# A quantised conv and a mixture of experts on 8 cores: auxiliary work moved between ScalarE, GpSimd and VectorE, and the order of the steps

## The chip, the cores and the metric

The kernel runs on the 8 cores of one Trainium2 chip, each core on its own 4 of 32 images, with no exchange between cores. The time is the device time of the slowest core, in microseconds; the median of several runs is given.

## The reference

```python
# layer 0: x is (32, 64, 56, 56); weight (64, 64, 3, 3)
ws = max(mean(|w|), eps);  qw = clip(round(w / ws), -1, 1) * ws
amax = max(|x|) per channel over all 32 images;  xs = 127 / amax
qx = clip(round(x * xs), -128, 127) / xs
x = conv3x3(qx, qw) + bias
# layer 1
xn = group_norm(x, 32 groups) * gn_scale + gn_bias      # 2 channels a group
t = xn as tokens (C = 64)
probs = softmax(t @ Wg)                                 # 8 experts
gates = the top 2, renormalised
h = silu(t @ w1[e] + b1[e]) * (t @ w3[e] + b3[e])       # I = 128
routed = sum_e gates[e] * (h @ w2[e] + b2[e])
shared = silu(t @ sw1 + sb1) * (t @ sw3 + sb3) @ sw2 + sb2
out = x + routed + shared
```

## The kernel before, in words

An image lies as 128 partitions (two row parities by 64 channels) by 1568 positions, in 4 tiles of 392 (TN). Every core reads all 32 images for the per-channel maximum (VectorE's L770), then quantises its own, convolves image 0 and image 1, and normalises image 0. Until then TensorE mostly waits. After that it goes image by image, p = 0 to 3.

An image is 36 steps, one for each tile and each of 9 experts (the shared one first, for all 4 tiles: steps 0 to 3). A step k is: 8 "up" matmuls of 392 columns (L1291: weights in a high and a low part, for g and for u, for both halves of the tokens), the silu of g by ScalarE (L689, tile s), the product with u by VectorE (L1050, tile h; every fourth h lies in mstage), and the "down" matmuls in true fp32 (L1330, tile ye), which ScalarE evacuates with their bias (L701, tile yes). An expert's result is multiplied by its gates and added to acc: the products ("mix") are VectorE's for odd experts (L1074, prod) and GpSimd's for even ones (L534, pprod; in image 0 for every fourth), the adds are GpSimd's (L545). The mix of step k stands at step k + 4, in image 0 from FIRST_MIX on at a slower slope. TensorE's downs of steps k-3 and k-2 stand together at odd k ("pairs"); in image 0 before step 14 the down of step k-2 stands at each step k.

Three PSUM slots hold g and u: the up of g at step k waits for h of step k-2, the up of u for the silu of step k-1. The fourth bank pair, ye, is shared by the downs and the auxiliary matmuls.

Under the steps of image p the next image, n = p + 1, is prepared, at steps that tables at the top of the file fix (AT_..., and FIRST_... for what runs under image 0): statistics (L894) and their aggregate on VectorE, group mean by a matmul (L1209), deviation on VectorE (L909, L910), group variance by a matmul (L1215), rstd on GpSimd (L520), affine factors (L919, L920) and the normalised image xn (L936) on VectorE, the tokens' high part on ScalarE (L613, tiles toka and tokb, rounded to fp32r) and their low part on VectorE (L946, xn less the high part), the router matmuls at step 16 (L1225), which need every low part, the logits at step 18 (fp32, L1235), the top-2 chain of 12 small VectorE instructions on 98x256 elements (L965 to L998), tanh on ScalarE (L619), and 7 instructions for the gates (L1006 to L1024). The gates are transposed by TensorE at step 0 of their own image (L1246; for image 0 at step FIRST_GT, in two parts gt_hi and gt_lo of fp32r), copied by ScalarE (gT) and go through a DRAM tensor to be broadcast into amring. Image 0's own router chain runs under image 0. Images p + 2 are quantised by VectorE (L846) and rounded by ScalarE (L629), and convolved by TensorE at the end of images 0 and 1 (48 matmuls, L1156).

Each engine runs its instructions in the written order. VectorE's order in a step is: h, statistics, the small instructions of the step but the last, the mixes, the last small one, affine, xn, low parts, quantisation. ScalarE's is: silu, auxiliary copies, tanh, high parts, rounding, evacuations.

## Time and profile before

| | |
|---|---|
| median of 3 runs | 495.83 us (495.5 to 496.43) |
| profiled execution | 497.34 us; span of its slowest core (core 6) 495.8 us |
| spans of the 8 cores | 491.3 to 495.8 us, granted clock 0.992 to 0.998 |
| silu, L689, mean of 144 | 916 ns |
| evacuation, L701, mean of 108 | 588 ns |
| h, L1050, mean of 108 | 1031 ns |
| product on VectorE, L1074, mean of 57 | 591 ns |
| add on GpSimd, L545, mean of 70 | 1070 ns |
| one load of ScalarE's function table | 1283 ns |

The span is that of the slowest core from its first to its last instruction; the device time is longer by what lies around it. An engine's busy share is an average over the whole span: until about 115 us the core reads images and sets up, and only behind that do the steps run.

### The profile page before, as it was taken

How to read it: one execution, taken by the hardware profiler on the slowest of the kernel's cores; microseconds unless marked ns; L12 is line 12 of the kernel's file. 1: busy time of each engine (PE TensorE's matmuls, PEld its weight loads, DVE VectorE, ACT ScalarE, POOL GpSimd, SP SyncE). 2: the span in 40 equal slices, each digit the busy share in tenths (PEclk: the TensorE clock that was granted, in tenths of full speed). 3: DMA queues.
4: the chain of work that ended last, by engine and by line, in shares of the span. 5: the costliest groups of instructions: out<-in, count | busy, mean ns of one | idle time of the engine just before them, and what ended most of it. 6: DMA issues, size and time to landing. Idle time of an engine off the chain costs nothing.

```text
span 495.8 us, 8254 instructions; the slowest of 8 cores (491.3 to 495.8 us)
## 1 busy us (share of the span) xinstructions
PE 393.0 (79%) x2102; PEld 292.0 (59%) x2102; DVE 347.6 (70%) x466; ACT 260.5 (53%) x364; POOL 208.1 (42%) x206
## 2 busy tenths in 40 slices
PE   0000001998998999999989999999899999999994
PEld 0000001997765776696757776976577677667762
DVE  2578866947688699928786996176959955654555
ACT  0010000258567476636785766367666666666663
POOL 6000000050000268736357576154656674366664
PEclk9999999999999899999999999999999999999999
DMA  8999899650004708606614460084050508405420
GB/s 233 284 321 324 293 269 320 186 131 3 0 1 111 159 2 201 156 18 140 163 50 113 100 147 18 9 175 102 2 146 20 130 20 179 104 16 131 113 52 16
DMA packets 12844, 61.46 MB, mean 124 GB/s; under 512 B 2816, under 2 KB 5504, under 8 KB 10624
## 3 DMA queue, kind: packets, MB, share of 16 engines
q1 hardware_dynamic: 10992, 59.01, 45.1%
q10 hardware_dynamic: 1808, 1.93, 1.6%
q8 instruction: 19, 0.31, 0.3%
q14 instruction: 25, 0.20, 0.2%
HBM read 54.91 MB, written 3.61 MB: 118 GB/s over the span
## 4 chain that ended last, share of the span: by engine, by line
PE 69%; DMA 13%; DVE 8%; issue 5%; ACT 4%; POOL 0%; SPq 0%; POOLq 0%; DVEq 0%; ACTq 0%
PE slot L1291 39%; PE ye L1330 18%; DMA amring<-in_x 13%; PE slot L1156 6%; DVE amall L770 3%; PE ye L1259 2%; ACT s L689 2%; PE ye L1225 1%; DVE h L1050 1%; ACT tokb L613 1%; DVE mstage L1050 1%; DVE tokb L946 1%; ACT toka L613 1%; PE ye L1235 1%; DVE prod L1074 0%
## 5 line engine op out<-in xcount | busy, mean ns | idle before, releaser
L1291 PE MATMUL slot<-toka,mw 128*128 128x392 f32 x576 | 206.7, 359 | 7.2 <-DVE h L1050 3.9
L1291 PE MATMUL slot<-tokb,mw 128*128 128x392 f32 x576 | 197.1, 342 | 0.0
L1050 DVE SCALAR_TENSOR_TENSOR h<-slot,b_sb,s 128x784 f32<-128x784 f32 x108 | 111.3, 1031 | 94.0 <-ACT s L689 89.4
L689 ACT ACTIVATE s<-slot,b_sb 128x784 f32<-128x784 f32 x144 | 131.9, 916 | 55.4 <-PE slot L1291 53.7
L1291 PEld LDWEIGHTS slot<-toka,mw 128*128 128x128 f32 x576 | 108.7, 189 | 56.3 <-issue 52.0
L545 POOL TENSOR_TENSOR acc<-acc,prod 128x392 f32<-128x392 f32 x70 | 74.9, 1070 | 141.0 <-DVE prod L1074 139.4
L1291 PEld LDWEIGHTS slot<-tokb,mw 128*128 128x128 f32 x576 | 109.0, 189 | 0.0
L1330 PE MATMUL ye<-h,w_sb 128*64 128x392 f32 x432 | 87.6, 510 | 0.2 <-ACT yes L701 0.2
L701 ACT ACTIVATE yes<-ye,b_sb 128x392 f32<-128x392 f32 x108 | 63.4, 588 | 41.5 <-PE ye L1330 38.1
L770 DVE TENSOR_REDUCE amall<-amring 128x1 f32<-128x1568 f32 x28 | 49.6, 1784 | 19.9 <-DMA amring<-in_x 19.7
L545 POOL TENSOR_TENSOR acc<-acc,pprod 128x392 f32<-128x392 f32 x54 | 57.9, 1072 | 11.0 <-POOL pprod L534 11.0
L514 POOL TENSOR_TENSOR mw<-mstage,mw 128x256 fp32r<-128x256 f32 x9 | 6.3, 737 | 93.1 <-ACT mw L666 93.1
L1330 PEld LDWEIGHTS ye<-h,w_sb 128*64 128x64 f32 x432 | 24.3, 135 | 32.2 <-issue 32.2
L1259 PE MATMUL ye<-half_sb 128*128 128x128 f32 x68 | 10.8, 337 | 40.4 <-DVE amall L770 40.4
L1050 DVE SCALAR_TENSOR_TENSOR mstage<-slot,b_sb,s 128x784 f32<-128x784 f32 x36 | 37.1, 1030 | 7.6 <-ACT s L689 7.6
L534 POOL TENSOR_TENSOR pprod<-yes,amring 128x392 f32<-128x392 f32 x35 | 37.4, 1069 | 0.0
L1254 PE MATMUL ye<-wsum,half_sb 128*128 128x1 f32 x2 | 0.6, 346 | 44.2 <-DVE wsum L790 44.2
L1259 PEld LDWEIGHTS ye<-half_sb 128*128 128x128 f32 x68 | 10.6, 252 | 40.5 <-issue 40.5
L1074 DVE TENSOR_TENSOR prod<-yes,amring 128x392 f32<-128x392 f32 x57 | 33.3, 591 | 0.1
L629 ACT ACTIVATE q_own<-qtmp,magic_sb 128x784 fp32r<-128x784 f32 x6 | 5.6, 943 | 49.8 <-DVE qtmp L846 49.8
L1330 PE MATMUL ye<-mstage,w_sb 128*64 128x392 f32 x144 | 30.0, 494 | 0.0
L1254 PEld LDWEIGHTS ye<-wsum,half_sb 128*128 128x128 f32 x2 | 0.5, 309 | 44.2 <-issue 44.2
(111 smaller groups left out, 356.3 us busy)
## 6 DMA issues: line engine op xcount, KB each, us to landing
amring<-gates_d SPq DMA_DIRECT2D x32, 784.0 KB, 10.2
amring<-in_x SPq DMA_DIRECT2D x29, 784.0 KB, 8.6
out<-acc SPq DMA_DIRECT2D x16, 196.0 KB, 2.1
xin<-in_x SPq DMA_DIRECT2D x3, 784.0 KB, 6.7
q_oth<-q_own SPq DMA_DIRECT2D x6, 391.5 KB, 5.2
amring<-in_x SPq DMA_DIRECT2D x3, 392.0 KB, 6.2
mstage<-in_w ACTq DMA_DIRECT2D x1, 1152.0 KB, 7.8
amring<-in_x SPq DMA_DIRECT2D x2, 196.0 KB, 6.6
```

The lines of the kernel that those rows point to most:

```text
L534: pool.tensor_tensor(pprod[:], ye_sb[k % YE_RING][:], gb[t % 2][:, e - 1, :], ALU.mult).then_inc(mixed_p, 1)
L545: pool.tensor_tensor(acc[t][:], acc[t][:], product(p, k)[:], ALU.add).then_inc(acc_done, 1)
L613: act.activation(tok[par][a][half, part], x1[par][half, part], ACT.Identity, scale=gain[half, 0:1], bias=shift_sb[half, 0:1]).then_inc(th_ ...
L689: act.activation(s_sb[k % 2][:], g_slot(k)[:, :, 0:TN], ACT.Silu, bias=b13_sb[:, expert_of(k), 0:1]).then_inc(s_done, 1)
L701: act.activation(ye_sb[k % YE_RING][:], ye[k % 2][:, 0:TN], ACT.Identity, bias=b2_sb[:, expert_of(k):expert_of(k) + 1]).then_inc(ye_read, 1)
L770: dve.tensor_reduce(amall[:, 0, i * AM_RING + j + 1:i * AM_RING + j + 2], amring[:, j, :], AX.X, ALU.max, apply_absolute_value=True).then_ ...
L1050: dve.scalar_tensor_tensor(h_sb[k % H_RING][:], u_slot(k)[:, :, 0:TN], b13_sb[:, expert_of(k), 1:2], s_sb[k % 2][:], ALU.add, ALU.mult).th ...
L1074: dve.tensor_tensor(product(p, k)[:], ye_sb[k % YE_RING][:], gb[t % 2][:, e - 1, :], ALU.mult).then_inc(mixed_v, 1)
L1156: ins = pe.matmul(conv_out[t], cw[:, k, hl, dx].rearrange("p a c -> p (a c)"), (q_own, q_oth)[k][n % 2][:, t * TR:(t + 1) * TR, dx:dx + W] ...
L1259: pe.matmul(ye[0][:, 0:P], half_sb[:], half_sb[:], start=True, stop=True)
L1291: ins = pe.matmul(out[:, a, 0:TN], mw[:, expert_of(k), w, part, :], tok[par][a][:, tokens(k)], start=start, stop=not start)
L1330: ins = pe.matmul(ye[k % 2][a * C:(a + 1) * C, 0:TN], w2_sb[:, expert_of(k), :], h_sb[k % H_RING][:, a, :], start=True, stop=True)
```

## The change

Eleven things change together.

- The downs stand in pairs at odd steps from step 0 of image 0 on, at the end of the step, behind the auxiliary matmuls; all auxiliary matmuls write the second ye bank.
- For images 1 to 3, xn is written by ScalarE (xn_all, two halves) and not by VectorE.
- The deviation is two ScalarE instructions (Square, Identity) and not two of VectorE.
- For images 1 to 3 the affine factors are three GpSimd instructions and not two of VectorE.
- For images 1 to 3, two products of the top-2 chain and three instructions of the gates go from VectorE to GpSimd, between its products and adds.
- The gates are transposed in one fp32 part; the cast, the subtraction and the rounded identity go.
- Statistics and mean of images 2 and 3 come earlier, high parts stand at 6 and 10, low parts at 9, 11, 13 and 15.
- Under image 0: high parts at 8 and 12, xn at 10 and 14, low parts at 11 and 15, two each.
- Image 0's gates are transposed at step 10 and not 12; its mixes start at 16 and not 17.
- The two quantisations stand at 17 and 19.
- The top-2 chain and the gates of images 1 to 3 end at step 26 and not 31.

```diff
-BATCH_FROM = 14
-AT_STATS, AT_AGGR, AT_MEAN, AT_DEV, AT_VAR, AT_RSTD, AT_AFFINE, AT_APPLY = (0, 1, 1, 2), 3, 4, 5, 6, 6, 8, (9, 11)
-AT_HIGH, AT_LOW = (10, 10, 12, 12), (11, 13, 13, 15)
-AT_QUANT, AT_ROUND, AT_ROUTE, AT_LOGITS = (17, 17), (18, 20), 16, 18
-AT_TOP, AT_TANH = (19, 19, 19, 21, 21, 21, 23, 23, 23, 25, 25, 25), 24
-AT_GATES = 27, 27, 27, 29, 29, 29, 31
+AT_STATS, AT_AGGR, AT_MEAN, AT_VAR, AT_RSTD = (-1, -1, -1, 0), 1, 2, 4, 5
+AT_HIGH, AT_XN, AT_LOW = (6, 6, 10, 10), (8, 12), (9, 11, 13, 15)
+AT_QUANT, AT_ROUND, AT_ROUTE, AT_LOGITS = (17, 19), (18, 20), 16, 18
+AT_TOP, AT_TANH = (19, 19, 20, 21, 21, 21, 23, 23, 23, 24, 25, 25), 24
+AT_GATES = 25, 25, 26, 26, 26
+TOP_ON_POOL, GATES_ON_POOL = (2, 9), (2, 3, 4)
 FIRST_ROUTE, FIRST_LOGITS = 3, 4
-FIRST_TOP, FIRST_TANH, FIRST_GATES, FIRST_GT = (5, 5, 5, 6, 6, 6, 7, 7, 8, 8, 8, 9), 8, (9, 9, 10, 10, 10, 11, 11), 12
-FIRST_STATS, FIRST_AGGR, FIRST_MEAN, FIRST_DEV, FIRST_VAR, FIRST_AFFINE, FIRST_APPLY = (3, 3, 4, 4), 5, 6, 7, 8, 10, (11, 12)
-FIRST_HIGH, FIRST_LOW = (11, 11, 12, 12), (12, 13, 14, 15)
-FIRST_SHARED, FIRST_MIX = 12, 17
+FIRST_TOP, FIRST_TANH, FIRST_GATES, FIRST_GT = (5, 5, 5, 5, 6, 7, 7, 7, 7, 7, 8, 8), 8, (9, 9, 9, 9, 9), 10
+FIRST_STATS, FIRST_AGGR, FIRST_MEAN, FIRST_VAR = (3, 3, 3, 3), 3, 5, 6
+FIRST_HIGH, FIRST_XN, FIRST_LOW = (8, 8, 12, 12), (10, 14), (11, 11, 15, 15)
+FIRST_SHARED, FIRST_MIX = 12, 16
 EARLY_TOKENS = 2
 XH = len(AT_QUANT)
 SHIFTS = 4
-NH = len(AT_APPLY)
+NH = len(AT_XN)
...
-    return sum(at < (p, k) for at in AUX_AT.values())
+    return sum(at <= (p, k) for at in AUX_AT.values())
...
-def batched(p, k):
-    return p > 0 or k >= BATCH_FROM
 def downs(p, k):
-    if not batched(p, k):
-        return [(p, k - 2)] if k >= 2 else []
     if k % 2 == 0:
         return []
-    return [(p, m) if m >= 0 else (p - 1, m + STEPS) for m in (k - 3, k - 2)]
+    return [(p, m) if m >= 0 else (p - 1, m + STEPS) for m in (k - 3, k - 2) if p or m >= 0]
...
+def by_pool(n, j, table):
+    return n > 0 and j in table
...
-            p, k = AUX_AT[n, what]
-            return ye[1 if p < 0 else (k + 1) % 2]
+            return ye[1]
...
+        def times_rev(engine, n, j):
+            after(engine, n, 2 if j == 2 else 8)
+            engine.tensor_tensor(eq[:], eq[:], rev_b, ALU.mult).then_inc(top_link, 1)
+        def gate_values(engine, n, j):
+            if j == 2:
+                after(engine, n, 13)
+                engine.tensor_tensor(gt[:], oh1[:], over_e(p1), ALU.mult).then_inc(top_link, 1)
+            if j == 3:
+                engine.tensor_tensor(gr[:], oh2[:], over_e(p2), ALU.mult).then_inc(top_link, 1)
+            if j == 4:
+                after(engine, n, 15)
+                engine.tensor_tensor(gt[:], gt[:], gr[:], ALU.add).then_inc(gates_done, 1)
...
+            def affine(n):
+                pool.wait_ge(rstd_done, n + 1)
+                pool.wait_ge(th_done, tok_parts(n - 1, TILES, 1))
+                pool.wait_ge(xn_done, xn_parts(n - 1, TILES))
+                pool.tensor_tensor(gain[:], rstd[:], gns_sb[:], ALU.mult).then_inc(gain_done, 1)
+                pool.wait_ge(gain_done, 2 * n - 1)
+                pool.tensor_tensor(shift_sb[:], ngmean[:], gain[:], ALU.mult).then_inc(gain_done, 1)
+                pool.wait_ge(gain_done, 2 * n)
+                pool.tensor_tensor(shift_sb[:], shift_sb[:], gnb_sb[:], ALU.add).then_inc(affine_done, 1)
             pool.wait_ge(consts, N_CONST)
             std(0)
             std(1)
+            affine(1)
...
+            def small(n, first, last):
+                if n > 1 and first <= AT_RSTD < last:
+                    std(n)
+                    affine(n)
+                for j in TOP_ON_POOL:
+                    if first <= AT_TOP[j] < last:
+                        times_rev(pool, n, j)
+                for j in GATES_ON_POOL:
+                    if first <= AT_GATES[j] < last:
+                        gate_values(pool, n, j)
...
             def body(p, prep):
-                for k in range(STEPS + LAG):
-                    if k >= LAG and on_pool(p, k - LAG):
-                        gate(p, k - LAG)
-                    if k >= LAG + TILES and not in_tail(p, k - LAG):
-                        add(p, k - LAG)
-                    if p and prep and k == AT_RSTD:
-                        std(p + 1)
+                at = 0
+                for k in range(TILES, STEPS):
+                    if prep:
+                        small(p + 1, at, mix_at(p, k))
+                    at = mix_at(p, k)
+                    if on_pool(p, k):
+                        gate(p, k)
+                    if not in_tail(p, k):
+                        add(p, k)
...
+                act.wait_ge(aux_read, aux_use(n, "mean") + 1)
+                act.activation(dev_sq[:], mv[:, 0:1], ACT.Square, bias=ngmean[:, 0:1]).then_inc(sq_done, 1)
+                act.wait_ge(sq_done, n + 1)
+                act.activation(dev2[:], dev_sq[:], ACT.Identity, bias=mv[:, 1:2]).then_inc(dev_done, 1)
...
+            def xn_all(n, par, j):
+                part = slice(j * POS // NH, (j + 1) * POS // NH)
+                act.wait_ge(affine_done, n + 1)
+                if j == 0:
+                    act.wait_ge(tl_done, tok_parts(n - 1, TILES, 1))
+                    if n == 1:
+                        act.wait_ge(q_done, XH * 2)
+                act.activation(xn[:, part], x1[par][:, part], ACT.Identity,
+                               scale=gain[:, 0:1], bias=shift_sb[:, 0:1]).then_inc(xn_done, 1)
...
-            def deviation(n):
-                dve.wait_ge(mean_done, n + 1)
-                dve.wait_ge(aux_read, aux_use(n, "mean") + 1)
-                gn(n, 0, dve.tensor_tensor(dev[:], mv[:, 0:1], ngmean[:], ALU.add))
-                dve.scalar_tensor_tensor(dev2[:], dev[:], dev[:, 0:1], mv[:, 1:2], ALU.mult, ALU.add
-                                         ).then_inc(dev_done, 1)
-            def affine(n):
-                if n:
-                    dve.wait_ge(th_done, tok_parts(n - 1, TILES, 1))
-                dve.wait_ge(rstd_done, n + 1)
-                gn(n, 1, dve.tensor_tensor(gain[:], rstd[:], gns_sb[:], ALU.mult))
+            def first_affine():
...
+                for t in range(TILES):
+                    if prep and at_stats[t] < 0:
+                        stats(n, npar, t)
...
-                    pe.wait_ge(ye_read, STEPS * p + k - 2)
+                last = STEPS * p + k // 2 * 2 - 3
+                if p >= 0 and last >= 0:
+                    pe.wait_ge(ye_read, last + 1)
...
-                    for m, part in enumerate((gt_hi, gt_lo)):
-                        ins = pe.matmul(aux(n, "gates")[0:GRP * E, b * RB:(b + 1) * RB],
-                                        part[:, b * GRP:(b + 1) * GRP, :].rearrange("p g e -> p (g e)"), ident_r[:],
-                                        start=(m == 0), stop=(m == 1))
+                    ins = pe.matmul(aux(n, "gates")[0:GRP * E, b * RB:(b + 1) * RB],
+                                    gt[:, b * GRP:(b + 1) * GRP, :].rearrange("p g e -> p (g e)"), ident_sb[:],
+                                    start=True, stop=True)
...
-                pe.wait_ge(aux_read, aux_before(*at))
+                if k % 2:
+                    pe.wait_ge(aux_read, aux_before(*at))
...
-                    for q, m in downs(p, k):
-                        down(q, m, (p, k))
...
                     if prep and k == AT_LOGITS:
                         logits(n)
+                    for q, m in downs(p, k):
+                        down(q, m, (p, k))
```

## Rows read from the trace of the kernel before

**Rows 1.** The page: busy time and share of TensorE, and its granted clock in 40 slices.
```profile
PE 393.0 (79%) x2102; PEld 292.0 (59%) x2102; DVE 347.6 (70%) x466; ACT 260.5 (53%) x364; POOL 208.1 (42%) x206
...
PEclk9999999999999899999999999999999999999999
```

**Rows 2.** The chain that ended last, in order of time: start us, us, what.
```profile
141.90 1.64 PE slot L1291 x8
144.34 1.64 PE slot L1291 x8
...
220.89 1.41 PE slot L1291 x8
...
317.70 1.42 PE slot L1291 x8
...
404.96 1.61 PE slot L1291 x8
...
441.85 3.07 PE slot L1291 x16
...
446.39 3.09 PE slot L1291 x16
```

**Rows 3.** The same chain in image 1: steps 10, 18, 20 and 24 begin.
```profile
244.54 0.93 PE slot L1291 x4
...
267.01 1.62 PE slot L1291 x8
...
272.25 3.10 PE slot L1291 x16
...
281.38 3.09 PE slot L1291 x16
```

**Rows 4.** Timeline of TensorE: start us, us, instruction, idle before it and releaser.
```profile
109.09 0.35 PE L1215 MATMUL ye<-dev,group_sb 128*128 128x1 f32 x2 [0.31 <-DVE dev L910]
...
152.32 0.44 PE L1291 MATMUL slot<-toka,mw 128*128 128x392 f32 x1
...
162.10 0.42 PE L1225 MATMUL ye<-toka,wg_r 128*128 128x392 f32 x1 [1.80 <-DVE tokb L946]
...
168.15 0.44 PE L1291 MATMUL slot<-toka,mw 128*128 128x392 f32 x1
...
259.91 0.41 PE L1291 MATMUL slot<-toka,mw 128*128 128x392 f32 x1 [1.04 <-DVE h L1050]
...
262.45 0.42 PE L1225 MATMUL ye<-toka,wg_r 128*128 128x392 f32 x1 [0.88 <-DVE tokb L946]
```

**Rows 5.** Timeline of VectorE in image 1, steps 12 to 15.
```profile
250.58 1.50 DVE L936 TENSOR_SCALAR xn<-x,gain,shift_sb 128x784 f32<-128x784 f32 x1
...
257.01 1.69 DVE L946 TENSOR_TENSOR toka<-xn,toka 64x784 fp32r<-64x784 f32 x1
```

**Rows 6.** Groups of instructions, shapes apart: xcount, busy us, mean ns, idle before.
```profile
L514 POOL TENSOR_TENSOR mw<-mstage,mw 128x256 fp32r<-128x256 f32 x9 | 6.3, 737 | 93.1 <-ACT mw L666 93.1
L613 ACT ACTIVATE toka<-x,shift_sb,gain 64x784 fp32r<-64x784 f32 x6 | 6.2, 1036 | 0.0
...
L1235 PE MATMUL ye<-fold_sb,lgT 128*98 128x64 f32 x32 | 3.4, 250 | 0.0
...
L971 DVE TENSOR_TENSOR eq<-eq,rev_sb 98x256 f32<-98x256 f32 x4 | 3.1, 776 | 0.4
```

**Rows 7.** Timeline of VectorE in image 1, steps 19 to 22.
```profile
274.51 0.43 DVE L971 TENSOR_TENSOR eq<-eq,rev_sb 98x256 f32<-98x256 f32 x1
...
277.22 0.41 DVE L974 TENSOR_REDUCE mx<-eq 98x32 f32<-98x256 f32 x1
277.73 1.13 DVE L977 TENSOR_TENSOR oh<-eq,mx 98x256 f32<-98x256 f32 x1
...
280.02 1.02 DVE L1050 SCALAR_TENSOR_TENSOR h<-slot,b_sb,s 128x784 f32<-128x784 f32 x1
```

**Rows 8.** Timeline of GpSimd in the same stretch.
```profile
281.72 1.04 POOL L545 TENSOR_TENSOR acc<-acc,prod 128x392 f32<-128x392 f32 x1 [1.91 <-DVE prod L1074]
```

More of the change, by code:

```diff
@@ L290, in conv_moe @@
         gr = sb("gr", [RB, 2 * BLK, E])
-        gt_hi = sb("gt_hi", [RB, 2 * BLK, E], F32R)
-        gt_lo = sb("gt_lo", [RB, 2 * BLK, E], F32R)
         gT = sb("gT", [GRP * E, TN])
@@ L741, in body @@
                             t_high(n, npar, i // 2, i % 2)
+                    for j in range(NH):
+                        if prep and at_xn[j] == k:
+                            xn_all(n, npar, j)
                     if ahead and k in AT_ROUND:
                         x_round(p + 2, AT_ROUND.index(k))
-                    if batched(p, k):
-                        for q, m in downs(p, k):
-                            expert_out(q, m)
+                    for q, m in downs(p, k):
+                        expert_out(q, m)
                 if not prep:
@@ L1030, in _ @@
             aggregate(0)
-            deviation(0)
-            affine(0)
-            apply(0, 0, 0)
+            first_affine()
+            first_apply(0)
             for a in range(2):
@@ L1113, in body @@
                         small(n, k, False)
-                    if prep and k == (AT_DEV if p else FIRST_DEV):
-                        deviation(n)
                     if p == 0:
@@ L1127, in body @@
                         small(n, k, True)
-                    if prep and k == (AT_AFFINE if p else FIRST_AFFINE):
-                        affine(n)
-                    for j in range(NH):
-                        if prep and at_apply[j] == k:
-                            apply(n, npar, j)
                     for i in range(2 * NH):
@@ L1338, in body @@
                     up_u(p, k, par, prep)
-                    for q, m in downs(p, k):
-                        down(q, m, (p, k))
                     if p == 0 and k == FIRST_ROUTE:
@@ L1354, in body @@
                         logits(n)
+                    for q, m in downs(p, k):
+                        down(q, m, (p, k))
                 if ahead:
```

102 lines of the change are left out of this document (39 added, 63 removed).

## The prediction

> **What bounds the kernel now.** I read the page first: TensorE's matmuls are busy 79% of the span, VectorE 70%, ScalarE 53%, GpSimd 42%, and the granted clock stands at 9 tenths or more in nearly every slice [rows 1]. So TensorE bounds the second part of the span, and the question is only where it waits. Then I read the chain of work in order of time [rows 2]. In image 3, which prepares nothing, a pair of steps (16 up matmuls and two steps' down matmuls) takes 446.39 - 441.85 = 4.54 us, with no gap. I call 4.55 us the ideal pair; 18 pairs are 81.9 us. In image 0, before step 14, where each step does its own down, one step takes 144.34 - 141.90 = 2.44 us [rows 2], 2.44 - 4.55/2 = 0.165 us over the paired rate.
>
> Image 1 lasts 317.70 - 220.89 = 96.8 us and image 2 lasts 87.3 [rows 2]. Image 1 holds a conv of 9.0 us. Against 81.9 us that leaves 5.9 and 5.4 us: needed extra matmuls and waits. The chain shows where: from step 10 to step 18 of image 1 there are 267.01 - 244.54 = 22.5 us for four pairs (18.2 us) [rows 3], an excess of 4.3, and image 2 repeats it. TensorE's timeline shows two waits in it, 1.04 us for VectorE's h and 0.88 us for the low part tokb ahead of the router matmuls [rows 4]. VectorE's timeline says why h is late: beside xn (1.50 us) and a low part (1.69) it has its two h of 1.03 in each pair [rows 5]. In image 0 steps 14 to 17 take 168.15 - 152.32 = 15.8 us where two pairs and the router (8 matmuls, 1.4 us) would take 10.55; the router alone waits 1.80 us for tokb [rows 4].
>
> **The change, part by part.**
>
> *Pairs from image 0's first step.* Steps 0 to 13 hold 12 downs: 12 x 0.165 = -2.0 us. But the down of step 0 no longer fills the time ahead of step 3, whose up waits for tile 3's tokens. The step before it already waits for tile 2's. Tile 3's low parts follow one h later, and step 3 comes a down (1.0) earlier: +0.6.
>
> *Gates in fp32.* 32 short matmuls of gt_hi and gt_lo become 16 fp32 ones, and VectorE's cast and subtraction ahead of them go. The nearest row is the logits' fp32 matmuls of the same kind with 64 columns where the gates have 98 [rows 6]. The pair of steps 18 and 19 that holds the logits is 272.25 - 267.01 = 5.24 us [rows 3], 0.69 over ideal. Taken as 0.43 for columns and 0.27 for changing the matmul's kind, 98 columns make 0.92. Now the gates cost 8 x 98 columns, 0.33 us at the rate of the up matmuls (1.43 us for 8 of 392). So +0.6 us an image, on the chain, in each of four; below by 0 if the kinds cost nothing to change, +0.9 if each matmul waits for its weights. I put 0.5 in image 0.
>
> *Normalised image to ScalarE.* VectorE loses two xn of 0.67 to 1.50 us an image [rows 5]; ScalarE gains two passes over 784 elements with two operands per partition. Its row of that shape is the high part's, 1036 ns [rows 6]. In a pair ScalarE has two silus (0.92) and two evacuations (0.59), 3.0 of 4.55 us, so an xn in a pair without high parts is covered. A pair with two high parts holds 5.1 us: the second silu comes 1.5 us late, h behind it, and the up of the next pair's second half just misses it, which costs about 0.24. That is so now too, at steps 10 and 12; now it is 6 and 10.
>
> *Low parts at 9, 11, 13, 15.* In steps 12 to 15 VectorE keeps two h, one product and one low part in a pair: 1.03 x 2 + 0.55 + 1.1 to 1.7 = 3.7 to 4.3 of 4.55 us. So both waits of images 1 and 2 go. Steps 10 to 17 of image 1 become 18.2 + router 1.6 + 0.24 = 20.05, from 22.5: -2.4; image 2: -2.1. Between -1 and -2.5, as the last low part at step 15 has only about 0.3 us of cover.
>
> *Deviation to ScalarE, affine to GpSimd.* Off the chain in images 1 to 3: mean now comes at step 2, and the high parts at 6. In the head TensorE waits 0.31 us for dev [rows 4], behind two VectorE instructions. ScalarE's two follow its own copy: -0.3 (0 if they take 0.3 us more).
>
> *What else moves.* The statistics of images 2 and 3 stand ahead of the first h of an image, behind a conv of 9 us, while VectorE waits. Mean and router matmuls come ahead of the downs of their step, and the second down waits for their copy by ScalarE (0.2 to 0.5 us), under the first down's 0.7. No DMA is added or removed, and SP's queue keeps its order. Each of these I cost at 0; if the conv did not cover the statistics, 1.7 us an image.
>
> *Image 0, steps 8 to 17.* Here I see two new waits. High parts stand at 8, so silu 9 and h 9 come 1.5 us late, and all five gate instructions stand behind h 9. Silu 9 ends about 5.1 us after step 8 starts, h 9 at 6.1, the gates (two of 0.18, three of 0.42 with gaps) at 7.8; TensorE wants them at 4.55 + 1.54 + 0.24 = 6.3: +1.5 us. Behind TensorE there, all up matmuls queue. And both low parts of the second half stand at 15 behind h 15 and the shared product. With xn in the way of silu 15, h 15 ends 4.97 us after step 14 starts, the product at 5.5, two low parts of 0.97 at 7.44; the router's place is 4.55 + 1.54 = 6.1: a wait of 1.4 in place of now 1.80 and the slow pairs ahead of it. Steps 14 to 17: 9.1 + 0.24 + 1.45 + 1.4 = 12.2 from 15.8: -3.6. Steps 0 to 13: -2.0 + 0.6 + 0.5 + 1.5 + 0.2 for the high parts at 8 and 12, +0.8. The gates' loads land in time: the copy of the gates comes some 16 us ahead of the first product that needs them.
>
> *Products to GpSimd.* Two of the top-2 chain (the first has a mean of 776 ns on VectorE [rows 6]) and three of the gates move. GpSimd's price: its 128x256 row, 737 ns [rows 6]. GpSimd is idle 1.91 us in a pair [rows 8], so each of these is covered by itself. The chain through it is not. The product of step 20 comes behind GpSimd's add of that step (1.03): 277.6 + 0.7 = 278.3 in the times of image 1, against 277.22 for VectorE's next instruction now [rows 7]; behind that, a two-input instruction waits out GpSimd's next one, as oh does now at 1.13 us [rows 7]. h of step 22 started at 280.02 and must end by 281.38, when the next pair starts [rows 3, 7]. It has 0.3 us of room and I find it 0.8 late: +0.5 an image, and +0.2 where the quantisation stands at 19. In steps 18 to 35 of image 0 VectorE is the fuller one; it loses about 4 us of work and gains these waits: -0.3.
>
> The Trainium skill (GPSIMD Engine Reference, Elementwise — side-by-side cycle accounting) says that VectorE is about twice as fast as GpSimd at two-input elementwise work and should keep it. By that rule all five products go the wrong way: each would lose what it took on VectorE once more, 5 x 0.43 x 3 = 6.5 us if all of it lay on the chain, and the time would be near 498; that is the outcome that rival 3 reaches by another way. The row agrees on the speed, 737 ns against an undisturbed 430 on VectorE, but the 776 of the same product in the mean holds VectorE's waits for GpSimd [rows 6, 7], which a product on GpSimd does not pay, so I price by the rows.
>
> **The sum.** Head -0.3; image 0 +0.8 - 3.6 - 0.3 = -3.1; image 1 -2.4 + 0.6 + 0.7 = -1.1; image 2 -2.1 + 0.6 + 0.5 + 0.2 = -0.8; image 3 +0.6 for its gates. Together -4.7 us. The profiled execution took 497.3 us (span 495.8), 1.5 over the median of the runs; I take the difference from the median: 495.83 - 4.7 = 491.1, and predict 491.
>
> **Rivals.**
> 1. *The two new waits of image 0 are not there and the hand-overs are covered* (silu 9 gets in ahead, the lock falls the other way): -1.5 - 1.0 - 1.7 more: 487. For it: all three rest on sums of small orders, each within 1.5 us. Chance 0.22.
> 2. *VectorE stays late at 12 to 15.* More GpSimd work holds two-input instructions back, each low part takes its 1.69 us [rows 5], and the router waits as now: 2.0 + 1.5 are not won: 494.6 to 495.5. Against it: nothing moved to GpSimd runs in those steps. Chance 0.13.
> 3. *Slower: VectorE waits for GpSimd twice in each top-2 chain*, at 21 and 25, each time for an add, the product and the next product (1.03 + 0.74 + 1.03), less 0.7 of room: 2.1 us, twice in three images, 12.6 in place of my 1.7: 502. It decides from 1.2 us a hand-over on (5.7 us more in six). For it: h 22 has only 0.3 us of room. Against: the second hand-over has a lighter pair behind it. Chance 0.12.
> 4. *A table load at each Square*: 1.3 us each way on ScalarE by the one load in the page, 8 in all, 3 to 8 us on the chain: 496 to 499. Chance 0.03.
>
> The forecast case, 489 to 494, has 0.50. The range 486.5 to 495.2 leaves out the slower cases and the ends. A change of 0.2% (1.0 us) is about what can be told from none. Faster: 0.50 + 0.22 + 0.04 of rival 2 = 0.76; same 0.10; slower 0.14.
>
> **What would show it.** Right: steps 14 to 17 of image 0 near 12 us; no wait for h or tokb at 12 to 17 of images 1 and 2, and four pairs there near 20 us; the first pair of images 1 to 3 near 5.4 us; a wait for the gates at step 10 of image 0; a small one for h at 24. Wrong: gaps on TensorE of over 1 us at steps 22 to 27 in each image, a longer GpSimd queue into image 1's start, a second table load.

## The result and the profile after

The changed kernel takes 498.05 us in the median of six runs, beside 495.75 us for the kernel before on the same chips. Two of the six were in a slow state with a lower clock (510.14 and 531.56 us), and every ratio here is of fast runs alone, with its 95% interval in brackets. The ratio is 1.0039 (1.0024 to 1.0054): 0.4% slower, 1.9 us, where 491 us and a gain had been forecast. The profiled execution took 497.84 us, its span 496.3 us on core 1.

The page, with the rows that answer to [rows 1]: busy time and share of each engine, and the granted clock in 40 slices.

```profile
PE 392.4 (79%) x2102; PEld 291.9 (59%) x2102; DVE 328.7 (66%) x423; ACT 266.0 (54%) x377; POOL 219.1 (44%) x230
...
PEclk9999999999989999999999999999999999999998
```

VectorE lost 18.9 us of work and 43 instructions, GpSimd and ScalarE gained 11.0 and 5.5 us, and TensorE's work is what it was. The busy shares show a relieved VectorE, and no gain. The time is in the steps. From the starts of the matmuls I took the time of each step on all 8 cores of the profiled execution, and give medians over the cores:

| stretch | before | after | difference | predicted |
|---|---|---|---|---|
| image 0, steps 0 to 13 | 37.4 | 39.1 | +1.7 | +0.8 |
| image 0, steps 14 to 17 | 15.8 | 12.3 | -3.55 | -3.6 |
| image 0, steps 18 to 35 | 52.7 | 56.3 | +3.6 | -0.3 |
| image 1 | 96.8 | 95.9 | -0.95 | -1.1 |
| image 2 | 87.4 | 87.5 | +0.1 | -0.8 |
| image 3 | 90.9 | 91.6 | +0.65 | +0.6 |

These add up to +1.6 us; the head gives back 0.3. The sum is too small by some tenths, because in the first two rows the cores fall into two groups that a median hides (see the clock, below): from the first up matmul to the last instruction the slowest core took 381.3 us before and 383.3 after, +2.1. Of the 6.6 us between forecast (-4.7) and result (+1.9), 3.9 lie in one row, the second half of image 0.

TensorE's timeline of that part (columns as in [rows 4]), with the gates at step 10 ahead of it:

```profile
143.01 1.03 PE L1256 MATMUL ye<-ident_sb,gt 98*64 98x98 f32 x8 [1.78 <-DVE gt L410]
...
152.92 0.44 PE L1301 MATMUL slot<-toka,mw 128*128 128x392 f32 x1
...
160.67 0.42 PE L1236 MATMUL ye<-toka,wg_r 128*128 128x392 f32 x1 [1.22 <-DVE tokb L985]
...
165.18 0.44 PE L1301 MATMUL slot<-toka,mw 128*128 128x392 f32 x1
...
180.77 0.42 PE L1301 MATMUL slot<-toka,mw 128*128 128x392 f32 x1 [0.59 <-DVE h L1063]
...
192.74 0.41 PE L1301 MATMUL slot<-toka,mw 128*128 128x392 f32 x1 [2.39 <-DVE h L1063]
...
200.30 0.42 PE L1301 MATMUL slot<-toka,mw 128*128 128x392 f32 x1 [1.28 <-DVE h L1063]
```

Steps 14 to 17 are the rows at 152.92 and 165.18: 12.26 us, 12.2 predicted. The three rows at the end are steps 24, 28 and 31, each waiting for an h of VectorE: 4.3 us together. The kernel before waits for h at two places of this stretch, 1.5 us (its core 6):

```profile
188.23 0.42 PE L1291 MATMUL slot<-toka,mw 128*128 128x392 f32 x1 [0.72 <-DVE h L1050]
...
202.72 0.42 PE L1291 MATMUL slot<-toka,mw 128*128 128x392 f32 x1 [0.80 <-DVE h L1050]
```

What made the wait of 2.39 us at step 28 stands in VectorE's timeline (same columns):

```profile
184.08 0.41 DVE L1017 TENSOR_TENSOR eq<-lg,m 98x256 f32<-98x256 f32 x1
184.42 1.97 DVE L1063 SCALAR_TENSOR_TENSOR h<-slot,b_sb,s 128x784 f32<-128x784 f32 x2
188.40 0.42 DVE L1022 TENSOR_REDUCE mx<-eq 98x32 f32<-98x256 f32 x1 [2.02 <-POOL eq L400]
...
191.57 1.02 DVE L1063 SCALAR_TENSOR_TENSOR h<-slot,b_sb,s 128x784 f32<-128x784 f32 x1
...
195.87 2.01 DVE L1087 TENSOR_TENSOR prod<-yes,amring 128x392 f32<-128x392 f32 x1
197.81 1.40 DVE L1087 TENSOR_TENSOR prod<-mstage,amring 128x392 f32<-128x392 f32 x1
199.13 1.02 DVE L1063 SCALAR_TENSOR_TENSOR h<-slot,b_sb,s 128x784 f32<-128x784 f32 x1
```

and in GpSimd's, same columns:

```profile
184.37 1.02 POOL L576 TENSOR_TENSOR acc<-acc,prod 128x392 f32<-128x392 f32 x1 [0.73 <-DVE prod L1087]
185.35 1.02 POOL L565 TENSOR_TENSOR pprod<-yes,amring 128x392 f32<-128x392 f32 x1
186.58 1.03 POOL L576 TENSOR_TENSOR acc<-acc,pprod 128x392 f32<-128x392 f32 x1 [0.20 <-POOL pprod L565]
187.56 0.74 POOL L400 TENSOR_TENSOR eq<-eq,rev_sb 98x256 f32<-98x256 f32 x1
...
194.39 0.63 POOL L405 TENSOR_TENSOR gt<-oh,p 98x256 f32<-98x256 f32 x1
194.98 0.63 POOL L407 TENSOR_TENSOR gr<-oh,p 98x256 f32<-98x256 f32 x1
195.76 0.73 POOL L410 TENSOR_TENSOR gt<-gt,gr 98x256 f32<-98x256 f32 x1
196.44 1.02 POOL L565 TENSOR_TENSOR pprod<-yes,amring 128x392 f32<-128x392 f32 x1
```

VectorE writes eq by 184.49. The product that it hands over takes 0.74 us, but stands behind an add, a product and an add of 1.02 us each, and starts at 187.56. VectorE has done its two h by 186.39 and then holds at mx, with the h of step 26 behind it in its queue: that h starts 5.2 us after the one before ends. The second stall is of another kind: at 195.87 VectorE's two-input products take 2.01 and 1.40 us. The last of GpSimd's gate instructions and the product behind it run beside the first, GpSimd's next add beside the second. So h of step 29 starts only at 199.13, which TensorE at 200.30 waited for.

The totals by waits (engine and tile, what it waited for: us in total, times, longest us):

```profile
PE slot L1301 <- DVE h L1063: 6.0, 7, 2.4
...
DVE mx L1022 <- POOL eq L400: 4.1, 3, 2.0
...
DVE mx L1002 <- POOL eq L400: 1.9, 3, 1.1
PE ye L1256 <- DVE gt L410: 1.8, 1, 1.8
```

VectorE waits for both of GpSimd's products in all three images, 6.0 us in all. In image 1 both stalls lie on the chain that ended last. In order of time, with the columns of [rows 2]:

```profile
245.73 3.07 PE slot L1301 x16
...
265.62 1.62 PE slot L1301 x8
...
276.01 0.75 POOL eq L400
276.85 0.43 DVE mx L1002
277.38 0.66 DVE oh L1005
...
279.18 1.03 DVE h L1063
280.35 3.11 PE slot L1301 x16
...
285.86 0.74 POOL eq L400
286.70 0.43 DVE mx L1022
```

The first two rows are steps 10 and 18 of image 1: 19.9 us for four pairs, where [rows 3] had 22.5 and 20.05 was predicted. Further on GpSimd stands in the chain twice. The first product ends at 276.76; the prediction had 278.3, and this image runs 1.4 us ahead of that, so 276.9. Call steps k and k + 1 pair k: pair 22 of image 1 takes 5.03 us and pair 26 5.15, where before had 4.56 in both.

The groups of the moved work (columns of [rows 6]):

```profile
L676 ACT ACTIVATE xn<-x,shift_sb,gain 128x784 f32<-128x784 f32 x6 | 6.3, 1052 | 0.0
...
L1256 PE MATMUL ye<-ident_sb,gt 98*64 98x98 f32 x32 | 3.7, 260 | 1.8 <-DVE gt L410 1.8
...
L400 POOL TENSOR_TENSOR eq<-eq,rev_sb 98x256 f32<-98x256 f32 x6 | 4.4, 738 | 0.0
```

The prices of the instructions were right: 1052 ns beside an estimate of 1036, 738 ns beside 737. The queues that they went into were not.

One more loss is not in any timeline row by itself. At step 10 of image 0 TensorE waits 1.78 us for the gates (1.5 predicted). Behind it, core 1 shows this (window, us, busy us of TensorE, weight loads, VectorE, ScalarE and GpSimd, granted clock, DMA share, GB/s):

```profile
143.00:147.00 4.00, 3.99 (x18) 3.32 (x20) 0.81 (x1) 2.34 (x3) 0.00 (x0) 0.57 0.11 25
```

and core 6, behind a wait of the same length, this:

```profile
140.00:144.00 4.00, 3.67 (x24) 2.54 (x24) 1.45 (x3) 2.50 (x4) 0.00 (x0) 1.00 0.13 29
```

A granted clock of 0.57 is mostly the lower level, 1.2 GHz. On cores 1 to 4 step 11 takes 4.39 to 4.68 us, on cores 0, 5, 6 and 7 3.09: 1.3 to 1.6 us more, and the slowest core is among those that pay.

The kernel before pays the same at another place. Its router waits 1.80 us at step 16 [rows 4], and behind that wait pair 16 takes 8.0 us on cores 0 and 3 and 9.5 on the other six. Core 6, one of the six, and core 0 there:

```profile
162.00:166.00 4.00, 3.90 (x14) 3.93 (x15) 1.02 (x1) 0.74 (x2) 0.00 (x0) 0.63 0.98 210
```

```profile
159.80:163.80 4.00, 3.90 (x22) 3.28 (x24) 1.30 (x2) 1.41 (x2) 0.00 (x0) 1.00 1.03 220
```

After the change pair 16, with a wait of 1.22 us, takes 7.4 us on all cores. So the dip of the clock moved from step 16 to step 10, and the slowest core of either kernel pays it once. On cores that never pay, steps 0 to 13 cost +1.0 and steps 14 to 17 give back 2.0.

### The profile page after: what moved, and what is told of

Same layout as the page of the kernel before. It is cut to its first block, busy times and chain, and to the rows that moved or that the text cites. A ratio compares the mean times of both kernels' runs of the same rounds, so it can differ in the third digit from the quotient of the medians.

```text
span 496.3 us, 8169 instructions; the slowest of 8 cores (492.1 to 496.3 us)
## 1 busy us (share of the span) xinstructions
PE 392.4 (79%) x2102; PEld 291.9 (59%) x2102; DVE 328.7 (66%) x423; ACT 266.0 (54%) x377; POOL 219.1 (44%) x230
## 4 chain that ended last, share of the span: by engine, by line
PE 66%; DMA 13%; DVE 9%; issue 6%; ACT 3%; POOL 1%; DVEq 0%; POOLq 0%; SPq 0%; ACTq 0%
PE slot L1301 37%; PE ye L1341 17%; DMA amring<-in_x 13%; PE slot L1166 7%; DVE amall L831 3%; PE ye L1269 2%; ACT s L751 2%; DVE h L1063 2%; PE ye L1236 1%; DVE prod L1087 1%; PE ye L1256 1%; DVE tokb L985 1%; POOL eq L400 1%; PE ye L1246 1%; ACT tokb L663 0%
## 5 line engine op out<-in xcount | busy, mean ns | idle before, releaser
L533 POOL TENSOR_TENSOR mw<-mstage,mw 128x256 fp32r<-128x256 f32 x9 | 6.4, 742 | 91.6 <-ACT mw L728 91.6
L1269 PE MATMUL ye<-half_sb 128*128 128x128 f32 x68 | 9.8, 317 | 40.1 <-DVE amall L831 40.1
L1087 DVE TENSOR_TENSOR prod<-yes,amring 128x392 f32<-128x392 f32 x57 | 38.8, 688 | 0.2
L565 POOL TENSOR_TENSOR pprod<-yes,amring 128x392 f32<-128x392 f32 x35 | 36.4, 1040 | 0.0
```

The source lines that it names most:

```text
L533: pool.tensor_tensor(mw[:, e, :, 1, :], mstage[:, e], mw[:, e, :, 0, :].bitcast(F32), ALU.subtract).then_inc(mw_low, 1)
L565: pool.tensor_tensor(pprod[:], ye_sb[k % YE_RING][:], gb[t % 2][:, e - 1, :], ALU.mult).then_inc(mixed_p, 1)
L1087: dve.tensor_tensor(product(p, k)[:], ye_sb[k % YE_RING][:], gb[t % 2][:, e - 1, :], ALU.mult).then_inc(mixed_v, 1)
L1269: pe.matmul(ye[0][:, 0:P], half_sb[:], half_sb[:], start=True, stop=True)
```

## The experiments

**Which hand-over costs.** Three kernels take products back from GpSimd to VectorE, at the same steps. The first takes both top-2 products back and leaves the gates:

```diff
-TOP_ON_POOL, GATES_ON_POOL = (2, 9), (2, 3, 4)
+TOP_ON_POOL, GATES_ON_POOL = (), (2, 3, 4)
```

> The two products of the top-2 chain back on VectorE in all images, the three gate instructions left on GpSimd. Theory A: the product at step 24 of image 0 stood on GpSimd behind an add, a product and an add of 1.03 us each, and VectorE idled 2.0 us for it; without it the wait of 2.39 us at step 28 falls below 0.5, that of 1.28 at step 30 (GpSimd's three gate instructions, then two products of VectorE at 2.0 and 1.4 us) stays; images 1 and 2 win back 0.5 and 0.2 at step 24. Time 495.3 to 496. Theory B: no change within 1 us of 498.

Measured: 494.32 us, ratio to the kernel before 0.9965 (0.9953 to 0.9978). VectorE's timeline at the place of the stall:

```profile
184.32 0.41 DVE L400 TENSOR_TENSOR eq<-eq,rev_sb 98x256 f32<-98x256 f32 x1
...
185.60 0.40 DVE L1022 TENSOR_REDUCE mx<-eq 98x32 f32<-98x256 f32 x1
...
189.38 1.02 DVE L1063 SCALAR_TENSOR_TENSOR h<-slot,b_sb,s 128x784 f32<-128x784 f32 x1
```

The product costs VectorE 0.41 us and mx follows at once; h of step 26 starts 3.7 us after the h before it ends, not 5.2. Pairs 22 and 26 of image 0 go from 5.83 and 7.03 to 5.17 and 5.87, those of images 1 and 2 to 4.55. Together 3.9 us come back: 1.9 in image 0, 1.2 and 0.8 in images 1 and 2. These two products alone turn the change from a gain into a loss. But the wait at step 28 did not fall below 0.5 us as expected: pair 26 stays 1.3 over an ideal pair, and so something else is late there too.

The second leaves the top-2 products on GpSimd and takes the gates back:

```diff
-TOP_ON_POOL, GATES_ON_POOL = (2, 9), (2, 3, 4)
+TOP_ON_POOL, GATES_ON_POOL = (2, 9), ()
```

> The three gate instructions back on VectorE in all images, the two top-2 products left on GpSimd. Theory A: the wait at step 28 of image 0 (2.39 us) stays, that at step 30 (1.28) goes, and so do the 0.6 us that steps 26 and 27 take over a pair in images 1 and 2: 495.5 to 496.5. Theory B: VectorE's queue is longer by three instructions, the wait at 28 or 30 grows: 498 to 500.

Measured: 500.2 us, 1.0082 (1.0065 to 1.0100), slower than the change itself: the rival of the expectation. The third takes all five back:

```diff
-TOP_ON_POOL, GATES_ON_POOL = (2, 9), (2, 3, 4)
+TOP_ON_POOL, GATES_ON_POOL = (), ()
```

> All five products back on VectorE in all images; all else of the change stays. Theory A: the waits of image 0 at 28 and 30 and the excess at 23 and 27 of images 1 and 2 go: 3.5 us in image 0 and 1 us in each of the others, 492.5 to 494, faster than the kernel before. Theory B: 497 to 500.

Measured: 494.95 us, 0.9983 (0.9970 to 0.9996), short of the 492.5 to 494 expected. In the step medians, against the first of the three, it wins 0.5 us in image 0, where VectorE's products ran beside the gates' on GpSimd, and loses 1.0 in images 1 and 2 together: there no instruction of VectorE waits for the gates. So both groups go to the same engine, in the same queue, and in images 1 and 2 one pays and the other costs. Steps 18 to 35 of image 0 take 53.95 us here, still 1.3 more than before, with nothing of the chain on GpSimd.

**Where it costs by image.** Only image 1's chain (it runs under image 0) goes back to VectorE:

```diff
 def by_pool(n, j, table):
-    return n > 0 and j in table
+    return n > 1 and j in table
...
-                    if first <= AT_TOP[j] < last:
+                    if n > 1 and first <= AT_TOP[j] < last:
...
-                    if first <= AT_GATES[j] < last:
+                    if n > 1 and first <= AT_GATES[j] < last:
```

> The change with all five GpSimd products of image 1's router chain, which run under image 0's steps, back on VectorE; images 2 and 3 keep them on GpSimd. From the runs that put both groups back in all images: image 0's steps 20 to 31 fall from 33.0 to 31.3 us (the waits at 22 and 26 shrink by 0.7 and 1.2, that at 30 moves to 28), images 1 and 2 stay as in the change, with 0.5 and 0.2 at 22 and 0.6 at 26. So the hand-over under image 0 is about half of the 4 us: ratio 0.998 to 1.002 against 1.004. If image 0 were the whole of it, the ratio would be 0.996 or less.

Measured: 497.56 us beside 497.57, 1.000 (0.9988 to 1.0012). The change stands at 1.0039 and the kernel with all of it on VectorE at 0.9983, so by ratio 0.39 of these 0.56% went with the chain under image 0. The step medians say the same: steps 18 to 35 of image 0 give back 2.3 us, of 3.3 that all three images give back with everything on VectorE. Some 70% of the loss, and not the half expected, stands under image 0.

**Distance or engine?** If GpSimd's slower instruction costs, it costs wherever it stands; if the stall is one of order, moving the readers away must remove it with both products still on GpSimd. Only the steps of the tables change, by one or two, those of the gates too:

```diff
-AT_TOP, AT_TANH = (19, 19, 20, 21, 21, 21, 23, 23, 23, 24, 25, 25), 24
-AT_GATES = 25, 25, 26, 26, 26
+AT_TOP, AT_TANH = (19, 19, 20, 22, 22, 22, 23, 23, 23, 24, 27, 27), 24
+AT_GATES = 27, 27, 28, 28, 28
```

> The change with both top-2 products still on GpSimd, but VectorE's next instruction one step further away: 22 and not 21 behind the product of step 20, 27 and not 25 behind that of step 24, and the gates two steps later. Theory: what costs is the distance, not GpSimd's work: with two to three steps the excess of image 1 at 22 (0.48) and 26 (0.60) goes below 0.15, image 0's at 26 (2.5 us over a pair) falls to 1.3 or less; ratio to before 0.995 to 1.000 against 1.004. Rival: GpSimd's work itself, through the port that it shares with VectorE, costs: the excess only moves, ratio 1.002 to 1.006.

Measured: 493.99 us beside 497.62, 0.9934 (0.9917 to 0.9952). The waits, with no line left in which VectorE waits for eq:

```profile
PE ye L1256 <- DVE gt L410: 1.8, 1, 1.8
...
PE slot L1301 <- DVE mstage L1063: 1.1, 1, 1.1
...
PE slot L1301 <- DVE h L1063: 0.6, 2, 0.4
```

TensorE's wait for h falls from 6.0 to 0.6 us (for every fourth h, in mstage, it rises from 0.2 to 1.1), and in images 1 and 2 all pairs from 20 to 32 take 4.54 or 4.55 us. The same five products run on GpSimd, beside the same work of VectorE. In images 1 and 2 it is the distance to the reader. In image 0 the pairs from 18 on are 3.3 us shorter than in the change and 1.4 shorter than with the top-2 products on VectorE. There the two moves are not separated: pair 30 falls from 6.02 to 4.63, and in the change that pair waited behind the gates' instructions, which also stand later here.

**The gates' wait and the clock.** Two kernels remove the wait at step 10 in different ways, both with the top-2 products on VectorE. One puts the transposes one step later:

```diff
-FIRST_TOP, FIRST_TANH, FIRST_GATES, FIRST_GT = (5, 5, 5, 5, 6, 7, 7, 7, 7, 7, 8, 8), 8, (9, 9, 9, 9, 9), 10
+FIRST_TOP, FIRST_TANH, FIRST_GATES, FIRST_GT = (5, 5, 5, 5, 6, 7, 7, 7, 7, 7, 8, 8), 8, (9, 9, 9, 9, 9), 11
```

> Both top-2 products on VectorE (as in the run that put them back), and image 0's gates transposed at step 11 and not 10. Theory: TensorE's wait of 1.78 us at step 10 is for the gates behind a late h 9, and its dip of the granted clock behind it costs up to 1.4 us more on some cores; one step later the wait is gone: steps 10 and 11 fall from 7.35 (median of the cores) to 5.5 us, and the time by 1.9, to 492.4. Rival: the gates' load lands a step later, the first product waits for it and h with it, and steps 16 to 18 give it back: no change from 494.3.

Measured: 493.29 us beside 498.0, 0.9902 (0.9886 to 0.9919). The other moves the high parts that delay silu 9:

```diff
-FIRST_HIGH, FIRST_XN, FIRST_LOW = (8, 8, 12, 12), (10, 14), (11, 11, 15, 15)
+FIRST_HIGH, FIRST_XN, FIRST_LOW = (9, 9, 12, 12), (10, 14), (11, 11, 15, 15)
```

> Both top-2 products on VectorE, and image 0's first two high parts on ScalarE at step 9 and not 8, the gates at step 10 as in the change. Theory: the high parts ahead of silu 9 are why h 9 and the gates are late; behind silu 9 they delay only evacuations. The wait at step 10 falls from 1.8 to below 0.4 us, the pair of 10 and 11 to 5.6 to 5.9, the time to 492.5 to 493. Rival: VectorE's chain of small instructions alone is too long for step 10: the wait stays above 1.2 us and the time at 494.

Measured: 493.41 us, 0.9903 (0.9886 to 0.9920). The wait is gone in the first and 0.59 us in the second. They bring pair 10 from 7.35 us, and 8.94 on the cores whose clock fell, to 6.03 and 6.15 on all cores (5.5, and 5.6 to 5.9, expected). Both fit the two predicted parts of the wait: the order of ScalarE's high parts makes h and the gates late, and the transposes wait.

What the clock costs stands in the traces. With the wait, six cores take 377.8 to 378.0 us from the first up matmul to the last instruction, and the two whose clock fell 379.7. Without it all eight take 376.6 to 376.8 (376.6 to 376.9 in the second). So the wait costs 1.2 us by itself and 3.0 on a core whose clock falls behind it. By ratio the two kernels gain 0.6%, or 3 us, on the first experiment, which ran on another chip. That ratio is not to be leaned on: the kernel of *Who writes xn*, below, has the wait too and nearly the first experiment's times from the first up matmul on (377.9 to 378.0, and 379.4 to 379.7 on six cores), but its ratio is 0.9930 beside 0.9965, on different chips. Beside that kernel, on the same chip, the two gain 1.6 and 1.5 us.

**Gates in fp32 or in two rounded parts.** The kernel with the transposes at step 11 gets its cast, its subtraction and its rounded identity back, the two VectorE instructions at step 27 (10 for image 0):

```diff
-AT_GATES = 25, 25, 26, 26, 26
+AT_GATES = 25, 25, 26, 26, 26, 27, 27
...
-                    ins = pe.matmul(aux(n, "gates")[0:GRP * E, b * RB:(b + 1) * RB],
-                                    gt[:, b * GRP:(b + 1) * GRP, :].rearrange("p g e -> p (g e)"), ident_sb[:],
-                                    start=True, stop=True)
+                    for m, part in enumerate((gt_hi, gt_lo)):
+                        ins = pe.matmul(aux(n, "gates")[0:GRP * E, b * RB:(b + 1) * RB],
+                                        part[:, b * GRP:(b + 1) * GRP, :].rearrange("p g e -> p (g e)"), ident_r[:],
+                                        start=(m == 0), stop=(m == 1))
```

> As the run with the gates at step 11, and the gates again transposed in two fp32r parts, with VectorE's cast and subtraction at step 27 (at step 10 for image 0). Theory: the fp32 transposition costs 0.5 us on TensorE in each of four images, nothing hides it, and the two VectorE instructions are hidden: the first pair of images 1 to 3 falls from 5.4 to 5.5 us to 4.9 to 5.0, the time by 2 us, to 490.5 if the one before it gives 492.4. Rival: the two instructions on VectorE at step 27 come into the stretch where GpSimd is fullest and cost what they save: no change.

Measured: 502.49 us, 1.0091 (1.0064 to 1.0119): 9.2 us over the kernel that it was built from, and not by the format. The waits:

```profile
PE slot L1312 <- DVE h L1073: 9.2, 7, 2.6
DVE gt_hi L416 <- POOL gt L413: 7.4, 3, 2.5
...
PE ye L1267 <- DVE gt_lo L419: 1.6, 1, 1.6
```

VectorE's cast stands one step behind GpSimd's last gate instruction, and waits 2.5 us for it in each of three images: pair 28 takes 7.32, 7.02 and 6.06 us. The edit had built a third hand-over of the same sort. The last row is image 0's own transposes, which wait for the subtraction one step ahead of them. With cast and subtraction at 31 and 33, five steps behind, image 0's both at 9, and its first high parts at 9:

```diff
-AT_GATES = 25, 25, 26, 26, 26, 27, 27
+AT_GATES = 25, 25, 26, 26, 26, 31, 33
```

> The run with two fp32r gate parts, but VectorE's cast and subtraction at steps 31 and 33 and not both at 27; besides, image 0's first high parts at 9, its gates at 11. Theory (hand-over): in that run the pair of steps 28 and 29 took 7.0 to 7.3 us because the cast stood right behind GpSimd's three gate instructions; four to five steps later GpSimd's result is old and the wait is gone: 28 to 31 back to 9.1 us in images 1 and 2, the 0.5 us of each transposition saved, ratio to the kernel before 0.985 to 0.988 (5.9 to 7 us faster). Rival (it is the cast's own lock or VectorE's load): the excess moves to 32 to 35 and the ratio stays above 0.995.

Measured: 491.75 us beside 497.62, 0.9884 (0.9870 to 0.9899), the fastest kernel of the study and faster than both kernels of the case. VectorE's wait for GpSimd's gates is gone, and pair 28 takes 4.61 us in image 0 and 4.54 in images 1 and 2. In the row that remains

```profile
PE slot L1312 <- DVE h L1073: 2.8, 3, 1.3
```

TensorE waits 2.8 us for h, as in the first experiment (2.7). The first pair of image 3, which holds nothing but the gates, takes 5.03 us with the two parts, 5.54 with fp32 and had 5.03 before: the fp32 form costs 0.5 us an image.

**Who writes xn.** The kernel of the first experiment, with xn of images 1 to 3 on VectorE again, at the same steps:

```diff
-                    for j in range(NH):
-                        if prep and at_xn[j] == k:
-                            xn_all(n, npar, j)
...
+                dve.tensor_scalar(xn[:, part], x1[par][:, part], gain[:, 0:1], shift_sb[:, 0:1], ALU.mult, ALU.add
...
+                    for j in range(NH):
+                        if prep and at_xn[j] == k:
+                            xn_vector(n, npar, j)
```

> Both top-2 products on VectorE, and xn of images 1 to 3 written by VectorE again (one tensor_scalar at each of the same two steps), all else as in the change, the spread low parts too. Theory A: both parts of the gain at steps 12 to 17 are needed; with xn at 12 on VectorE the pair of 12 and 13 goes back to 5.2 us and the router waits again: 1 to 1.5 us an image, 496 to 498. Theory B: the earlier and spread low parts alone do it: VectorE has room for 0.7 to 1.5 us, the pairs stay at 4.84 and 4.54, and ScalarE's lighter load even helps: 494 to 495.

Measured: 494.88 us beside 498.0, 0.9930 (0.9914 to 0.9947). Pair 16, which holds the router, changes by +0.4 us in image 1, -0.4 in image 2 and +0.3 in image 0; pairs 12 and 14 do not change. So most of what steps 12 to 17 gained comes from the low parts' new steps. The normalised image on ScalarE is worth nothing that these traces show.

**Pairs from step 0 alone,** in the kernel before:

```diff
-    if not batched(p, k):
-        return [(p, k - 2)] if k >= 2 else []
...
-    return [(p, m) if m >= 0 else (p - 1, m + STEPS) for m in (k - 3, k - 2)]
+    return [(p, m) if m >= 0 else (p - 1, m + STEPS) for m in (k - 3, k - 2) if p or m >= 0]
```

> The kernel before with one part of the change alone: pairs of downs from step 0 of image 0. Prediction on record: 12 downs at 0.165 us save 2.0, an added wait at step 3 costs 0.6: -1.4 us, ratio 0.997; steps 0 to 13 of image 0 from 37.4 to 36.0 us. Rival: the later downs make the first gates or products late and it saves nothing: 0.999 to 1.001.

Measured: 496.56 us beside 497.62, 0.9985 (0.9975 to 0.9995), -0.75 us, about half of the 1.4 predicted. And it does not come where it was predicted: steps 0 to 13 of image 0 take 37.5 us, not 36.0, where before had 37.4. Pairs 4 to 10 save 0.34 us each, 1.4 together and as priced. But pair 2 costs 0.9 and pair 12 0.6 more than before. The gain is at steps 14 and 15, where the kernel before passes from single downs to pairs: 5.2 us and not 6.3. Pair 16 is slow by the clock on two cores here and was on six. The predicted new wait ahead of tile 3 is there in TensorE's timeline:

```profile
120.31 0.42 PE L1290 MATMUL slot<-toka,mw 128*128 128x392 f32 x1 [1.56 <-DVE tokb L945]
...
122.57 0.42 PE L1290 MATMUL slot<-toka,mw 128*128 128x392 f32 x1 [0.58 <-DVE tokb L945]
```

0.58 us, 0.6 predicted.

**A further try.** The best kernel with the top-2 chain at the steps of the kernel before, the gates later, and an xn and a low part one step earlier under image 0:

```diff
-AT_TOP, AT_TANH = (19, 19, 20, 21, 21, 21, 23, 23, 23, 24, 25, 25), 24
-AT_GATES = 25, 25, 26, 26, 26, 31, 33
+AT_TOP, AT_TANH = (19, 19, 19, 21, 21, 21, 23, 23, 23, 25, 25, 25), 24
+AT_GATES = 27, 27, 28, 28, 28, 32, 34
...
-FIRST_HIGH, FIRST_XN, FIRST_LOW = (9, 9, 12, 12), (10, 14), (11, 11, 15, 15)
+FIRST_HIGH, FIRST_XN, FIRST_LOW = (9, 9, 12, 12), (10, 13), (11, 11, 14, 15)
```

> As the run before it, with the top-2 chain at the steps of the kernel before (19, 21, 23, 25), the gates two steps later, and image 0's second xn at 13 and its third low part at 14. Theory: the router's wait at 16 of image 0 falls from 1.2 to 0.4 us (one low part and not two behind h 15), the excesses at 26 and 30 of image 0 (1.3 and 1.5 us) fall by half: ratio 0.981 to 0.985. Rival: VectorE is full in image 0 from 16 to 31 whatever the order, its excess moves to 28 to 33: 0.986 to 0.989.

Measured: 492.22 us, 0.9892 (0.9874 to 0.9909). It missed its forecast of 0.981 to 0.985. Pair 16 of image 0 with the router stays at 7.37 us beside 7.41, and pair 14 takes 5.62 where the best kernel has 4.85: the low part moved forward only made its own pair late. The later tables remove most of the wait for h in image 0's second half (pair 26 from 5.86 to 5.07, pair 30 from 6.02 to 4.54). But pair 20 takes 0.5 us more there, the last pair with the conv 1.0 more, and pair 22 of image 1 0.4 more. As the rival had it, most of the excess moved.

## Why the prediction was wrong

The step that failed is *Products to GpSimd*. It priced the hand-over at +0.5 us an image, and its second half at nothing, and gave steps 18 to 35 of image 0 -0.3 net. There they measured +3.6. Of these, 2.3 us go when image 1's chain goes back to VectorE. The other 1.3 stay with every product on VectorE, and no term of the sum was for them.

*The hand-over.* I added one add of GpSimd ahead of the moved product and asked whether the product was covered. At step 24 three instructions stood ahead, an add, a product and an add, 3.1 us; and VectorE, which had reached its next instruction 2.0 us earlier, held the next h behind it. Rival 3 has this mechanism, and I gave it 0.12. Its price was too high: it put 2.1 us at each of six places (502 us), and the six VectorE waits are 6.0 us together on core 1, of which 3.9 reach TensorE in the medians. In image 1 the first hand-over cost 0.5 us as predicted; its second, which I held for covered because a lighter pair stands behind it, cost 0.6. In image 2 they cost 0.2 and 0.6. In image 0 the two cost 0.7 and 1.2: there VectorE also has the products of three experts in four, four products in three steps, and less room. I had reasoned on image 0 by its amount of work ("it loses about 4 us of work"), not by the order in its queue, which is what I had just done for image 1.

*The port.* Beside GpSimd's gate instruction, product and add VectorE's products took 2.01 and 1.40 us where the mean of that line is 0.69; step 31 waits 1.28 us for the h behind them. With all products on VectorE pair 30 takes 4.55 us and not 6.02, but pair 28 then takes 5.63 and not 4.63: net 0.5 us. The Trainium skill (SBUF — State Buffer, Who interferes with whom) says that a VectorE instruction with two inputs in SBUF contends with a GpSimd instruction that reads it, and that the shared ports are an exclusive lock. The trace agrees: the h at 194.92 in the same stretch, which has one of its two inputs in PSUM, took 1.03 us, its usual time.

*What is left of image 0.* With all five products on VectorE steps 18 to 35 of image 0 still take 53.95 us, 1.3 over the kernel before. Pairs 26 and 28 take 5.87 and 5.63 us, where before had 4.52 and 4.56 and a slow pair 30 (5.41). The sum put the chain's and the gates' earlier end (step 26 and not 31), the mixes' earlier start and the second quantisation at step 19 at nothing under image 0. The kernel with readers and gates later is 0.3 us over before in these steps, which points to the crowded chain, but no run changes only that. The cause of the 1.3 us stays open.

*The rule on elementwise work.* The prediction weighed a statement of the Trainium skill (GPSIMD Engine Reference, Elementwise — side-by-side cycle accounting) that VectorE should keep such work, which would have led to 498. The time came out at 498.05, but not for that reason: the kernel with the two products further from their readers is at 0.9934 with all five still on GpSimd, and gates on VectorE cost 1.0 us more in images 1 and 2. What each instruction takes, 738 against 426 ns, does not decide it there; its place in the queue does.

*The gates at step 10.* The wait was right, 1.78 us for 1.5. The clock behind it was not in the sum: up to 1.6 us on half the cores, the slowest among them. That is most of what the row of steps 0 to 13 has over the +0.8; on the other cores it is +1.0. The same dip was in the 15.8 us from which the -3.6 of steps 14 to 17 was taken: on the two cores that did not pay it before, these steps gain 2.0. After the change the router waits 1.22 us there and no core's clock falls. The prediction expected a wait of 1.4 us and had no word on the clock, so that 1.5 us of the -3.6 came out is luck.

*Pairs from step 0.* The -2.0 + 0.6 for steps 0 to 13 did not come there: with this part alone they take +0.15 us. Four pairs gave 1.4 us; the rest was lost at pairs 2 and 12.

*Low parts and router.* Right for image 1 (19.88 us for 20.05) and for steps 14 to 17 of image 0 (12.26 for 12.2; the router's wait 1.22 for 1.4). In image 2 the router still waits 0.56 us on core 1, and pair 16 takes 6.77 us for 5.94 in image 1: the last low part lasts 1.68 us there, against 0.97, beside a GpSimd add and product. The "0.3 us of cover" that I had noted for it was not enough, and 0.6 us more was lost. The sum also has 0.2 us for the quantisation at step 19 in image 2, under which nothing is quantised.

*Right in size:* the first pair of images 1 to 3 (5.42 to 5.54 us; 5.4 to 5.5), fp32 gates (+0.5 for +0.6; the two parts cost 0.48 us where the prediction had 0.33, and its own row gives 0.36), the head (no wait for the deviation: -0.3), the wait at tile 3, no second table load. Rivals 1 and 4 did not happen, rival 2 only at image 2's router. Nearly all signs named for "right" were there, and none of those for "wrong": no sign watched VectorE's waits for GpSimd. The range missed because its upper end, 495.2, was drawn from rival 2 and left rival 3 out whole, instead of letting it happen at a part of its price.

## What to carry to other kernels

An instruction of a dependent chain that moves to another engine costs the wait of its reader, not its own duration: list what stands ahead of it in the new queue at that step, and leave one or more steps before the first instruction that reads it, as the cast at 27 against 31 and the two top-2 tables in images 1 and 2 show. Work whose reader is far (these gates, in images 1 and 2) can pay on an idle engine even at 1.5 to 1.7 times the duration. Do that count for each stage by itself, and add to a wait of TensorE what its clock may lose behind it, in the kernel before as well as after.
